# A two-layer graph convolution on one core: indirect transfers without bounds checks, and another order in the first stage

## What was changed

Indirect transfers carry no bound any more. Edges that do not end their run get an index of their own behind the nodes (`NP` + the number of the edge), the output gets `EP` rows more, which the host cuts off, and the scatter writes them. DVE makes these indices with three operations instead of one, from an iota of POOL. In the first stage PE does the message of a group ahead of the first half of c2 and of x, and ACT the second pair of sign counts ahead of the last three normalisations.

```diff
+            pool.iota(outi[:].rearrange("p (g q) -> p g q", q=Q), pattern=[[GE, G], [P, Q]], base=NP, channel_multiplier=1)\
+                .then_inc(aside_set, 1)
             pool.wait_ge(src_in, 16)
 
-            def gather(to, rows, idx, bound, done):
+            def gather(to, rows, idx, done):
                 pool.indirect_dma_start(
-                    out=to, out_offset=None, in_=rows, in_offset=bass.IndirectOffsetOnAxis(ap=idx, axis=0),
-                    bounds_check=bound, oob_is_err=False).then_inc(done, 16)
+                    out=to, out_offset=None, in_=rows, in_offset=bass.IndirectOffsetOnAxis(ap=idx, axis=0))\
+                    .then_inc(done, 16)
...
                     pool.indirect_dma_start(
                         out=out, out_offset=bass.IndirectOffsetOnAxis(ap=outi[:, t:t + 1], axis=0),
-                        in_=YE[:, t, :], in_offset=None,
-                        bounds_check=NP - 1, oob_is_err=False).then_inc(scattered[g % NSCAT], 16)
+                        in_=YE[:, t, :], in_offset=None).then_inc(scattered[g % NSCAT], 16)
...
                     look_up(e, 0)
+                    message(e)
                     if i:
                         c2_half(i - 1, 0)
                         x_half(i - 1, 0)
-                    message(e)
                     h1_half(i, 1)
...
                 if edges:
                     roots(e)
+                if edges:
+                    signs(e, 1)
                 if 0 <= i - 3 < C:
                     normalise(i - 3, 4, ACT_ROWS)
-                if edges:
-                    signs(e, 1)
                 if 0 <= i - 2 < C:
                     std_of(i - 2)
...
                 chain(dve.tensor_tensor(outf[:], dsti[:], dstn[:], ALU.is_equal))
-                dve.scalar_tensor_tensor(out=outi[:], in0=outf[:], scalar=float(1 << 20), in1=dsti[:],
-                                         op0=ALU.mult, op1=ALU.add).then_inc(outi_set, 1)
+                dve.wait_ge(aside_set, 1)
+                chain(dve.tensor_tensor(spare[:], outi[:], dsti[:], ALU.subtract))
+                chain(dve.tensor_tensor(spare[:], spare[:], outf[:], ALU.mult))
+                dve.tensor_tensor(outi[:], spare[:], dsti[:], ALU.add).then_inc(outi_set, 1)
...
-    out = nc.dram_tensor("out_rows", (NP, D), F32, kind="ExternalOutput").ap()
+    out = nc.dram_tensor("out_rows", (NP + EP, D), F32, kind="ExternalOutput").ap()
```

More of the change, by code:

```diff
@@ L198, in build @@
         miss_set = sem("miss_set")
+        aside_set = sem("aside_set")
         wr2_zeroed = sem("wr2_zeroed")
@@ L441, in _ @@
                     for t in range(s * Q, s * Q + Q):
-                        gather(XG[:, s % NXG, t % Q, :], xrows, srci[:, t:t + 1], NP - 1, xg_in[s % NXG])
+                        gather(XG[:, s % NXG, t % Q, :], xrows, srci[:, t:t + 1], xg_in[s % NXG])
                 d = s - LAG
@@ L449, in _ @@
                     for t in range(d * Q, d * Q + Q):
-                        gather(YE[:, t, :], xrows, dsti[:, t:t + 1], NP - 1, xd_in[d % 2])
+                        gather(YE[:, t, :], xrows, dsti[:, t:t + 1], xd_in[d % 2])
             for par in (0, 1):
@@ L463, in _ @@
                 for t in range(g * Q, g * Q + Q):
-                    gather(XG[:, m % NXG, t % Q, :], table1, aggi[:, t:t + 1], EP + NZ - 1, xg_in[m % NXG])
+                    gather(XG[:, m % NXG, t % Q, :], table1, aggi[:, t:t + 1], xg_in[m % NXG])
             for k in range(NYN):
```

## What the kernel has to compute

```python
def _egnn_conv(x, src, dst, edge_attr, W_msg, W_edge, W_root, b):
    msg = x[src] @ W_msg + edge_attr @ W_edge
    agg = jax.ops.segment_max(msg, dst, num_segments=x.shape[0])
    agg = jnp.where(jnp.isneginf(agg), 0.0, agg)
    return agg + x @ W_root + b

c1 = leaky_relu(_egnn_conv(x, src, dst, edge_attr, W1_msg, W1_edge, W1_root, b1))
c2 = leaky_relu(_egnn_conv(c1, src, dst, edge_attr, W2_msg, W2_edge, W2_root, b2))
out = layernorm(x + c2)          # over the 96 features, no scale or shift
```

## Baseline

| | us |
|---|---|
| median of 3 runs | 1085.72 (1085.32 to 1086.12) |
| profiled execution | 1084.56 |
| its span in the trace | 1082.8 |
| busy PE / DVE / ACT / POOL | 911.6 / 926.3 / 780.5 / 808.8 |
| mean granted clock of TensorE | 0.965 |

### One profiled run, no edit

One profiled execution on the slowest core, in us unless ns is written; L12 is line 12 of the kernel. 1 busy time (PEld: TensorE's weight loads), 2 busy tenths in 40 slices (PEclk: granted clock), 3 DMA queues, 4 the chain that ended last, 5 costly groups with the idle time before them and its releaser, 6 DMA issues.

```text
span 1082.8 us, 23379 instructions
## 1 busy us (share of the span) xinstructions
PE 911.6 (84%) x5835; PEld 654.3 (60%) x5835; DVE 926.3 (86%) x3438; ACT 780.5 (72%) x2114; POOL 808.8 (75%) x792
## 2 busy tenths in 40 slices
PE   4789989999989989989799999999878788788840
PEld 2555555655656556656476666776667677677740
DVE  6888888888888888888889999999889998999960
ACT  3688888878888888887678888888754554555550
POOL 7777777777777777777377777777766777777775
PEclk9899999999999999998999999999989999999985
DMA  7478878878878878776556677667867666777620
GB/s 203 136 209 247 236 207 238 236 202 239 235 209 247 231 227 235 232 228 195 174 173 208 212 217 218 208 206 212 251 210 218 200 193 201 201 210 205 202 84 24
DMA packets 118262, 222.57 MB, mean 206 GB/s; under 512 B 25988, under 2 KB 46667, under 8 KB 118130
## 3 DMA queue, kind: packets, MB, share of 16 engines
q1 hardware_dynamic: 93042, 184.37, 56.7%
q0 software_dynamic: 25088, 36.72, 13.1%
HBM read 135.85 MB, written 87.00 MB: 206 GB/s over the span
## 4 chain that ended last, share of the span: by engine, by line
DVE 37%; PE 23%; issue 16%; ACT 13%; DMA 8%; POOL 2%; SPq 1%; DVEq 1%; ACTq 0%; POOLq 0%
DVE C L861 6%; PE p_c L522 6%; DVE ST L877 6%; ACT YN L713 5%; PE p_h L494 5%; DVE Y L869 4%; DMA XA<-agg_src 4%; DVE H L853 4%; ACT junk_a L704 4%; PE p_msg L551 4%; DVE SC L925 4%; DMA HD<-z_dst 3%; DVE MV L885 3%; PE p_x L502 2%; PE p_dst L562 2%
## 5 line engine op out<-in xcount | busy, mean ns | idle before, releaser
L713 ACT ACTIVATE YN<-Y,NM,RS 128x96 f32<-128x96 f32 x686 | 265.2, 459 | 17.8 <-DVE NM L894 17.8
L432 POOL DMA_INDIRECT XG<-table,aggi x196 | 208.4, 1063 | 77.4 <-issue 70.4
L432 POOL DMA_INDIRECT XG<-in_xrows,srci x196 | 201.6, 1028 | 61.1 <-issue 55.8
L472 POOL DMA_INDIRECT out_rows<-YE,outi x196 | 197.3, 1006 | 66.1 <-issue 55.7
L432 POOL DMA_INDIRECT YE<-in_xrows,dsti x196 | 200.5, 1023 | 59.7 <-issue 59.7
L522 PE MATMUL p_c<-wr,H 128*128 128x96 f32 x880 | 126.0, 288 | 51.4 <-DVE C L861 51.3
L494 PE MATMUL p_h<-XT,wr 128*96 128x512 f32 x306 | 159.7, 604 | 1.0 <-issue 1.0
L877 DVE BATCH_NORM_STATS2 ST<-Y 128x6 f32<-128x96 f32 x784 | 145.1, 248 | 13.8 <-DVE Y L869 0.5
L522 PEld LDWEIGHTS p_c<-wr,H 128*128 128x128 f32 x880 | 110.3, 197 | 76.3 <-DVE C L861 73.6
L925 DVE TENSOR_TENSOR_SCAN SC<-RUN,SC,p_msg 96x512 f32<-96x512 f32 x96 | 121.7, 1267 | 2.3 <-PE p_msg L551 1.5
L853 DVE SCALAR_TENSOR_TENSOR H<-H 96x512 f32<-96x512 f32 x153 | 101.6, 664 | 0.0
(11 more groups left out here) (142 smaller groups left out, 2133.5 us busy)
## 6 DMA issues: line engine op xcount, KB each, us to landing
XT<-in_xcols SPq DMA_DIRECT2D x98, 384.0 KB
out_rows<-YN SPq DMA_DIRECT2D x98, 384.0 KB
RUN<-same_run SPq DMA_DIRECT2D x98, 192.0 KB
SB<-in_src_flat SPq DMA_DIRECT2D x49, 256.0 KB
root_src<-RT SPq DMA_DIRECT2D x49, 192.0 KB, 4.6
table<-ROW SPq DMA_DIRECT2D x49, 192.0 KB
z_dst<-HD SPq DMA_DIRECT2D x49, 192.0 KB
agg_src<-XG SPq DMA_DIRECT2D x49, 192.0 KB, 4.1
```

The source lines that it names most:

```text
L432: pool.indirect_dma_start(out=to, out_offset=None, in_=rows, in_offset=bass.IndirectOffsetOnAxis(ap=idx, axis=0), bounds_check=bound, oob_ ...
L472: pool.indirect_dma_start(out=out, out_offset=bass.IndirectOffsetOnAxis(ap=outi[:, t:t + 1], axis=0), in_=YE[:, t, :], in_offset=None, bou ...
L713: last = act.activation(YN[:, c % NYN, r, :], Y[:, c % NY, r, :], ACT.Identity, bias=NM[:, c % NLN, r:r + 1], scale=RS[:, c % NLN, r:r + 1])
```

## Expected

The prediction took POOL to set the end from 539.7 us on and to cap the first stage's gain at its idle time: 1085.7 - 15 - 4 + 1, about 1068 us, range 1040 to 1085.

## Timing with the edit

Change in run time: -3.9%.

The kernel with the change takes 1043.11 us, median of 4 runs (1040.62 to 1043.93), beside 1085.52 us of the kernel before on the same chip: a ratio of 0.9607, 95% interval 0.9589 to 0.9625, 42.4 us faster. The profiled execution has a span of 1042.2 us, 40.6 us less than before.

The account below looks back on a forecast made before the run.

Parts of the forecast that it names:

- the cap of the first stage: End of first stage: POOL's eight gathers a step need 10.4 us, so the gain is capped at its 15 us idle time.
- the gathers' price: Indirect transfers without bounds: perhaps cheaper than 1.00 us; counted as 0.01 us in each of 392 behind the first stage, 4 us.
- lifts both caps: Good side, on POOL: a transfer 0.1 us cheaper raises both limits, and the end falls to about 1040 us.
- The gain in a step, 0.5 us: First-stage step of 9.7 us: message and signs moved ahead save 0.5 us in each of 49 steps, 25 us.
- PE's gap, 0.80 us ahead of c2: First-stage step: PE waits 0.80 us for DVE C; the message fills that and frees about 0.6 us behind c2.
- DVE's wait of 0.98 us for the signs: First-stage step: DVE waits 0.98 us for junk_a; signs ahead of normalisation take that wait away.
- POOL sets the end from 539.7 us on: Second-layer gathers to last scatter: POOL's path sets the end, so an earlier first gather shortens it if dense rows follow.
- more rows scattered and two more index operations cost about 1 us: Scatters write all 25,088 rows, some 4,700 more; two added index operations cost about 1 us, the sum's only added cost.
- The strongest way to the other side: Transfers without bounds 0.03 us longer, 588 on POOL: 18 us lost against 15 gained, 1089 us; slower given 0.12.

## Review

### Why the prediction was wrong: the direction held, the cap of the first stage was mis-sized

The kernel became 42.4 us faster (1043.1 us); 17.7 us had been forecast (1068 us), with a range down to 1040 us that still held the time.

**The main cause.** The first stage became 39.6 us shorter: the first second-layer gather went from 539.65 to 500.01 us. That took both halves of the change. The new order shortens the step of PE, ACT and DVE (one chunk and one group of edges, from one scan to the next) from 9.71 to 8.84 us, mainly by the earlier sign counts; gathers without bounds let POOL, which otherwise caps the stage, follow. The new order with the bounds kept took 1071.6 us (14 us gained), the missing bounds with the old order 1084.9 us (0.7 us gained, within the spread of the runs), and together they took 1043.1 us. Two thirds of the gain, 28 us, come only where both are there.

**That POOL's idle time caps the gain of the order (15 us): right as long as a gather's price stands.** With the bounds kept, the order gained 14 us, and POOL went from its last first-stage gather at 524.62 us to the next layer's at 525.92 us without a pause.

**The step that failed: the gathers' price was mis-sized, and it was counted in the wrong stretch.** The prediction took 0.01 us off each of the 392 transfers behind the first stage, 4 us in sum. A first-stage gather fell by 0.068 us in the mean (1028 and 1023 ns to 958 and 959 ns; the median from 997 to 944 ns), and 392 of them made POOL's part of the first stage 26.5 us shorter. The prediction added the cheaper transfers to the end of the program and held the cap fixed; they had to be added to the cap: 15 + 26.5 = 41.5 us, of which 39.6 came. With bounds put back on the first stage's gathers alone the kernel took 1067.6 us, close to the 1068 us of the prediction, whose sum describes that kernel; with bounds put back on all the others it took 1046.1 us. The range's lower end rested on a transfer 0.1 us cheaper that "lifts both caps", but the sum did not use it. So the range held the time by a case that the forecast had set aside.

**The gain in a step, 0.5 us: also too small, by 0.37 us.** 9.71 less 8.84 us is 0.87 us, in 49 steps 43 us; from the first scan to the last 39.1 us were gained. The prediction guessed from PE's gap, 0.80 us ahead of c2, and from DVE's wait of 0.98 us for the signs. Those waits lay in one loop. The chain of waits of the kernel before goes round it once in 9.71 us (start us, us, what):

```profile
200.73 0.53 ACT YN L713 x2
...
201.44 0.47 ACT YN L713
201.91 0.81 ACT junk_a L704 x4
...
202.81 0.09 DVE n_bk L917
...
203.62 0.68 DVE H L853
...
204.56 0.55 DVE C L861
...
205.15 1.13 PE p_c L522 x8
...
206.62 0.86 PE p_msg L551 x2
...
211.62 0.81 ACT junk_a L704 x4
```

YN are the normalisations, junk_a the sign counts, p_c is c2 and p_msg the message. Both moves take a piece out of this loop: the three normalisations ahead of the signs, from 200.73 to 201.91 us, and the 0.86 us of the message behind c2. What stays is nearly all PE's own work: with the change it is busy in 98% of the time from 100 to 400 us. With the signs moved and the message left, the step was 8.85 us and the kernel took 1045.6 us; with the message moved and the signs left, the steps were 9.50 and 8.85 us in turn, and it took 1060.8 us. At 25 us (0.5 us in 49 steps) the order itself would have been short of the 41.5 us that the lifted cap allowed, so both terms had to be larger.

**That POOL sets the end from 539.7 us on: only half of it.** POOL runs nearly without a pause there, but the dense rows and the third stage's own chain run beside it with little slack. The second-layer gathers became 16.6 us cheaper in sum, and the time from the first of them to the first scatter fell from 275.0 to 273.2 us: POOL's waits for the stores of agg_src grew from 7.0 to 21.3 us, and the first scatter still waited over 4 us for normalised rows. By the rule of the Trainium skill, Perfetto Trace Analysis, section Identifying the Most-Contended Engine, the engine with the highest occupancy comes first. Here the profile before has DVE at 86% and POOL at 75%, and this trace does not bear the rule out for POOL: from 60 us to its last gather of the first stage it never paused for more than 0.31 us, and these pauses of 0.30 us between two transfers are not in its 75%. The same page's section Optimization Strategy says that a kernel can have regimes in which the most-contended engine changes; the trace of the new order with the bounds kept agrees: its step is 8.86 us about 200 us into the run, and after 256 us there are steps of 9.7 to 13 us, where PE waits for POOL's gathers to land.

**That more rows scattered and two more index operations cost about 1 us: not contradicted.** The software queue moves 38.59 MB instead of 36.72 (some 4,870 rows more, where the prediction counted 4,700), the 196 scatters cost 197.3 us of POOL in both, and their stretch went from 258.3 to 259.1 us.

**The strongest way to the other side, a dearer transfer and 1089 us,** did not come: no kind of transfer got dearer in the mean. Its working also counted 588 indirect transfers where the kernel issues 784; at 0.03 us each, those are 24 us and not 18.

### What to carry to other kernels

Where two paths end a stage close together, a change to either is capped by the other; so add a cheaper operation first to the path on which it lies, stage by stage, and then take the later of the two ends. In this kernel an engine that issues at a fixed spacing was full when spacing times count filled the stage, however low its busy share: 8 gathers at 1.30 us are 10.4 us, against the 10.56 us in which a group of edges came in the mean. The 9.7 us of a single step are not the right thing to compare with, as 6 of the 55 steps of that stage carry no edges. And a change that measures next to nothing alone (no bounds: 0.7 us) can carry 28 us once the other path is shortened.

### What the runs showed of the hardware

A gather of 128 rows of 384 bytes with a bound takes POOL 0.997 us (median), and one without 0.944 us; the spacing falls from 1.30 to 1.25 us, and the 0.30 us between two stay. The views of single lines, with bounds on the first stage alone (instructions, then min/median/max in ns, and first and last start in us):

```profile
L435 POOLq MOVE  x392: 29/29/29, 2.7 to 516.1; - x196
L435 POOL DMA_INDIRECT XG<-in_xrows,srci x196: 992/997/1510, 3.7 to 500.8; - x196
L435 POOL DMA_INDIRECT YE<-in_xrows,dsti x196: 992/997/1520, 24.7 to 522.0; - x196
L435 POOL DMA_INDIRECT XG<-table,aggi x196: 938/944/1478, 523.3 to 792.7; - x196
```

Each transfer with a bound has a MOVE of 29 ns on POOL's queue beside it, which is gone without one. Where in the instruction the 53 ns lie stays open. Scatters gained less: 982 ns before and 969 ns without the bound in the median, 1006 ns in the mean of both, while they write all rows. A gather's instruction is not the transfer itself: in the kernel with the change, the chain of waits has the last source gather of a group over at 436.32 us and its rows awaited until 442.16 us:

```profile
435.38 0.94 POOL XG L435
436.32 0.30 issue
436.62 5.53 DMA XG<-in_xrows,srci
442.16 0.04 issue
442.20 0.64 PE p_src L545 x4
```

The Trainium skill, Perfetto Trace Analysis, section DMA Instruction — SWDGE (GPSIMD), says that the profiled end of such an instruction is the last descriptor's making and not the data's arrival; this trace agrees, with 5.8 us between the two. So here a late gather costs PE 5 to 6 us more than POOL's own rows show.
